# First experts: reading the second products' weights in place by a register of TensorE

### Which function is being tuned?

```python
# x: (2, 1024, 128); xn = layernorm(x) * ln_g + ln_b
logits = xn @ w_r.T + b_r                      # (tokens, 8)
top, who = top_k(logits, 2); share = softmax(top)
for e in who:                                   # the two experts of a token
    hid = gelu(xn @ W1[e] + b1[e])              # 128 -> 512
    x += share[e] * (hid @ W2[e] + b2[e])       # 512 -> 128
```

### What does the change do?

`down` reads the owner of its block into a register of TensorE and takes the second weights straight from `w2_all` at an address made from that register. GpSimd copies only the bias of each block, into 23 stages instead of 4. The biases of all 23 blocks of the first sequence are copied first; then GpSimd waits for the slots, issues the 16 scatters in a row, and weighs the gates behind them. The carved area of the old stages is kept in place, unused.

```diff
--- before.py
+++ after.py
@@ -2166,11 +2166,11 @@
             return view
 
         w2_all, b1_all, b2 = r.w2_all, r.b1_all, r.b2
-        w1, w2 = carve(P, STAGES, 512), carve(P, STAGES, 4 * D)
+        w1, _ = carve(P, STAGES, 512), carve(P, STAGES, 4 * D)
         gT = carve(E, N)
         x, xT = carve(P, RING, D), carve(P, 2, P)
         pre, hid = carve(P, 2, 4, P), carve(P, 2, 4, P)
-        b1 = sb("b1", [P, STAGES, 4])
+        b1 = sb("b1", [P, NB, 4])
         at[0] = 0
         qkv = carve(P, TILES, 3 * D)
         qk, av = carve(P, BUFS, H, H, HW), carve(P, 4, H, H, HW)
@@ -2196,7 +2196,7 @@
         x_in, y_out = [sem(f"x_in{k}") for k in range(RING)], [sem(f"y_out{k}") for k in range(4)]
         scattered = r.scattered
         gathered = [[sem(f"gathered{b}_{g}") for g in range(4)] for b in range(B)]
-        w2_staged = sem("w2_staged")
+        b1_staged = sem("b1_staged")
         x_turned, xT_ready, up_ready, pre_ready, hid_ready, down_ready, y_ready = (
             sem(k) for k in ("x_turned", "xT_ready", "up_ready", "pre_ready", "hid_ready", "down_ready", "y_ready"))
         gates_turned, gates_in, bias_ready, bias_added, xn_added = (
@@ -2269,10 +2269,9 @@
 
             def stage(n):
                 e = pool.value_load(r.owner[0:1, n // NB, n % NB:n % NB + 1], min_val=0, max_val=E - 1)
-                if n >= STAGES:
-                    pool.wait_ge(down_ready, n - STAGES + 1)
-                pool.tensor_copy(b1[:, n % STAGES, :].unsqueeze(1), b1_all[:, bass.ds(e, 1), :])
-                pool.tensor_copy(w2[:, n % STAGES, :].unsqueeze(1), w2_all[:, bass.ds(e, 1), :]).then_inc(w2_staged, 1)
+                if n >= NB:
+                    pool.wait_ge(pre_ready, n - NB + 1)
+                pool.tensor_copy(b1[:, n % NB, :].unsqueeze(1), b1_all[:, bass.ds(e, 1), :]).then_inc(b1_staged, 1)
 
             def offset(b):
                 hh = m.h[:, b * CH:(b + 1) * CH, :]
@@ -2292,13 +2291,10 @@
                 if n == 2:
                     second.power(pool)
                 stage(n)
-                if n == 12:
-                    pool.wait_ge(second.slot_in, 1)
-                if 12 <= n < 20:
-                    scatter(1, *jobs[2 * (n - 12)])
-                    scatter(1, *jobs[2 * (n - 12) + 1])
-                if n == 15:
-                    second.weigh(pool)
+            pool.wait_ge(second.slot_in, 1)
+            for t, k in jobs:
+                scatter(1, t, k)
+            second.weigh(pool)
             pool.wait_ge(second.owned, 1)
             for n in range(NB, ALL):
                 stage(n)
@@ -2341,12 +2337,14 @@
                 ins.then_inc(up_ready, 1)
 
             def down(n):
-                pe.wait_ge(w2_staged, n + 1)
+                if n == NB:
+                    pe.wait_ge(second.owned, 1)
+                e = pe.value_load(r.owner[0:1, n // NB, n % NB:n % NB + 1], min_val=0, max_val=E - 1)
                 pe.wait_ge(hid_ready, n + 1)
                 if n >= 2:
                     pe.wait_ge(y_ready, n - 1)
                 for c in range(4):
-                    ins = pe.matmul(ps_d[:, n % 2, 0:D], hid[:, n % 2, c, :], w2[:, n % STAGES, c * D:(c + 1) * D],
+                    ins = pe.matmul(ps_d[:, n % 2, 0:D], hid[:, n % 2, c, :], w2_all[:, bass.ds(e, 1), c * D:(c + 1) * D].rearrange("p e d -> p (e d)"),
                                     start=(c == 0), stop=(c == 3))
                 ins.then_inc(down_ready, 1)
 
@@ -2443,6 +2441,7 @@
                       .then_inc(wqkv_out, 1)
 
             spin(pe, m, ps[:, 4, :], 4)
+            pe.wait_ge(r.w2_in, 32)
             turn(0)
             turn(1)
             up(0)
@@ -2588,11 +2587,11 @@
         def _(dve):
             def bias(n):
                 dve.wait_ge(up_ready, n + 1)
-                dve.wait_ge(w2_staged, n + 1)
+                dve.wait_ge(b1_staged, n + 1)
                 if n >= 2:
                     dve.wait_ge(hid_ready, n - 1)
                 dve.tensor_tensor(pre[:, n % 2, :, :], ps_u[:, n % 2, :].rearrange("p (c s) -> p c s", c=4),
-                                  b1[:, n % STAGES, :].unsqueeze(2).broadcast_to([P, 4, P]), ALU.add).then_inc(pre_ready, 1)
+                                  b1[:, n % NB, :].unsqueeze(2).broadcast_to([P, 4, P]), ALU.add).then_inc(pre_ready, 1)
 
             def keep(n):
                 dve.wait_ge(down_ready, n + 1)
```

### Where does the old version spend its time?

The page is one execution under the profiler, slowest core; times in us unless marked ns, Lnnn a source line. Parts: engine busy times, 40 slices in busy tenths (PEclk is TensorE's granted clock), DMA queues, the critical chain, the costliest instruction groups (busy, mean ns, idle before and its releaser), DMA issues. The chain is left out here.

```text
span 1441.1 us, 29640 instructions
## 1 busy us (share of the span) xinstructions
PE 1124.6 (78%) x10464; PEld 789.2 (55%) x10464; DVE 1144.9 (79%) x2206; ACT 653.4 (45%) x1165; POOL 662.1 (46%) x578
## 2 busy tenths in 40 slices
PE   5878989999788987887777777777777776689770
PEld 3735665657578876744444444444444444577660
DVE  5666666655354689589999999999999998576994
ACT  4243434343343422155656565655555554202771
POOL 2033243335336662135555555555555555226244
PEclk9888999999899998999999999999999998788995
DMA  4090100010345610000000000000000000003882
GB/s 139 1 254 22 32 2 3 2 31 23 94 143 159 178 33 1 1 0 1 1 1 0 0 0 0 0 0 0 0 0 0 0 0 1 7 1 115 243 239 76
DMA packets 83654, 64.98 MB, mean 45 GB/s; under 512 B 14217, under 2 KB 74018, under 8 KB 83298
## 3 DMA queue, kind: packets, MB, share of 16 engines
q1 hardware_dynamic: 63138, 46.86, 11.6%
q0 software_dynamic: 4096, 8.40, 2.0%
q10 hardware_dynamic: 16320, 8.40, 2.0%
HBM read 43.70 MB, written 22.28 MB: 46 GB/s over the span
## 5 line engine op out<-in xcount | busy, mean ns | idle before, releaser
L1087 POOL TENSOR_TENSOR ta_ex<-ta_ex,ta_left 128x1024 f32<-128x1024 f32 x128 | 301.3, 2354 | 259.4 <-DVE ta_left L1136 259.4
L966 PE MATMUL ta_ps_t<-consts,ta_ex 128*128 128x128 f32 x1024 | 141.6, 282 | 150.8 <-POOL ta_ex L1087 148.7
L916 PE MATMUL ta_ps_s<-ta_kT,ta_qz 128*128 (+1 forms) x512 | 248.7, 610 | 0.4 <-ACT ta_ex L1018 0.4
L966 PEld LDWEIGHTS ta_ps_t<-consts,ta_ex 128*128 128x128 f32 x1024 | 112.1, 142 | 237.6 <-POOL ta_ex L1087 211.6
L1120 DVE MAX8 ta_top<-ta_ps_s 128x8 f32<-128x1024 f32 x128 | 156.5, 1223 | 5.2 <-PE ta_ps_s L916 5.2
L1126 DVE MATCH_REPLACE8 ta_left<-ta_etop,ta_ex 128x1024 f32<-128x1024 f32 x128 | 155.4, 1214 | 0.0
L1136 DVE MATCH_REPLACE8 ta_left<-ta_second,ta_left 128x1024 f32<-128x1024 f32 x128 | 155.3, 1214 | 0.0
L1131 DVE MAX8 ta_second<-ta_left 128x8 f32<-128x1024 f32 x128 | 155.3, 1214 | 0.0
L1018 ACT ACTIVATE ta_ex<-ta_ps_s,ta_ntop 128x1024 f32<-128x1024 f32 x128 | 140.3, 1096 | 0.0
L916 PEld LDWEIGHTS ta_ps_s<-ta_kT,ta_qz 128*128 128x128 f32 x512 | 89.5, 194 | 70.2 <-issue 66.6
L3222 ACT ACTIVATE l1h_score<-l1h_work 128x2048 f32<-128x2048 f32 (+1 forms) x40 | 68.4, 1710 | 106.3 <-PE l1h_work L3000 106.3
(11 more groups left out here) (699 smaller groups left out, 2491.8 us busy)
## 6 DMA issues: line engine op xcount, KB each, us to landing
l1f_arena<-in_L_ffn_W_dram SPq DMA_DIRECT2D x46, 256.0 KB, 3.2
l3e_packed<-l3f_packed SPq DMA_DIRECT2D x64, 160.0 KB, 3.4
l3f_rows<-l1f_zero SPq DMA_DIRECT2D x2, 2048.0 KB, 13.6
l3e_x<-l3f_rows SPq DMA_DIRECT2D x16, 256.0 KB, 4.1
l3e_outs<-l3e_y ACTq DMA_DIRECT2D x32, 128.0 KB, 3.4
l1f_rows<-l1f_zero SPq DMA_DIRECT2D x2, 1472.0 KB
l1f_arena<-l1f_rows SPq DMA_DIRECT2D x46, 64.0 KB, 2.9
l1e_outs<-l1e_y ACTq DMA_DIRECT2D x46, 64.0 KB
```

The source lines that it names most:

```text
L916: ins = pe.matmul(ps_s[:, i % 2, half * BANK:(half + 1) * BANK], qz[:, odd, h, :], kT[:, bass.ds(at.key0[i // PAIR] + half * BANK, BANK)], ...
L966: ins = pe.transpose(ps_t[:, j * P:(j + 1) * P], ex[:, i % 4, j * P:(j + 1) * P], m.ident)
L1087: pool.tensor_tensor(ex[:, i % 4, :], ex[:, i % 4, :], left[:, i % 4, :], ALU.subtract).then_inc(kept, 1)
```

### How fast was the old version?

| | before |
|---|---|
| median of 3 runs | 1441.29 us |
| the profiled execution's own time | 1442.87 us |
| its span | 1441.1 us |
| TensorE busy | 1124.6 us (78%) |
| VectorE busy | 1144.9 us (79%) |
| ScalarE busy | 653.4 us (45%) |
| GpSimd busy | 662.1 us (46%) |
| mean granted TensorE clock | 0.938 |
| `down` matmuls (L2349), 368 | 52.8 us busy, 13.6 us idle before them |

### What did the forecast say?

TensorE was taken to set the first-expert stage's pace wherever nothing waits, with GpSimd's scatters and weighing still delaying the gates. 1441.3 - 2.3 (stage, net) + 2 (register on TensorE's queue) = 1441.0 us, range 1433.5 to 1453.0.

### Faster or slower?

Run time stayed within half a per cent, down by 0.27%.

The changed kernel took 1436.59 us (median of 19 runs, 1431.93 to 1441.21) against 1440.02 us before (19 runs, 1437.59 to 1444.72): a ratio of 0.9973, 95% interval 0.9964 to 0.9981, or 3.9 us less (the medians alone differ by 3.4 us). The same kernel in a later session gave 0.998 (0.9965 to 0.9995), 2.9 us less. Differences between kernels are given from these ratios where nothing else is said.

The account below looks back on a forecast made before the run.

Parts of the forecast that it names:

- no change is likeliest: Whole kernel: 1441.0 us after 1441.3; chances faster 0.10, same 0.63, slower 0.27.
- The stall before block 13: First-expert stage, TensorE's first stall of 4.76 us: shrinks by 3.4 us; VectorE's slot chain, to 419.9, still delays the bias.
- The scatters start no sooner and cost 1.28 us each: GpSimd: 16 scatters from 420.15 to 440.7, weighing ends 441.6; TensorE reaches gate transposes about 434.5, waits 7 us.
- The half rate behind the new wait: TensorE after the gates wait: about 6 us of half rate; turn 23 at 447.0, 0.5 us lost after it.
- The register on TensorE's queue: Per block one owner load and four addresses, 0.86 us, mostly hidden; 0.04 us a block over 46 blocks: +2 us.
- strongest way to the other side: TensorE's queue not far enough ahead, each block waits 0.25 us for its register: +11.5 us, 1450.5 us; slower 0.27.

Follow-up runs that it names:

- slots two blocks sooner: Changed kernel with the second sequence's routing pulled forward (turn, logits, best, pick one block; counts, slots two), lifts of h behind: 1430.71 us, ratio 0.9945.
- slots sooner in the kernel before: Kernel before, weights still copied by GpSimd in its old order, with the second sequence's routing pulled forward by the same moves: 1436.68 us, ratio 0.9978.

### Why was the prediction right?

The forecast was "no change is likeliest", 1441.0 us, range 1433.5 to 1453.0. The measured time was 1436.59 us, ratio 0.9973: inside the range and within 0.5%, but 3.9 us faster where 0.3 us was forecast. The main cause of the outcome is that the change took one wait away and met the next: weights and biases no longer wait for GpSimd, but the gates and rows of the second sequence still come off a row of 16 scatters on GpSimd. Block 23, the first of the second sequence, is turned ("turn 23") 67.7 us behind the first block before and 63.1 us with the change, 4.6 us sooner. The new wait of 6.65 us and the 1.3 us that the half rate behind it costs took back 8.0 us; without them it would have been 12.6 us sooner (an estimate, the sum of the two). With 8 of the 16 scatters left out that wait was gone, block 23 was turned at 54.8 us, and the kernel took 0.9909 of the time before. With all 16 in place but started 4.8 us sooner it was turned at 57.0 us (ratio 0.9945).

- **The stall before block 13** was forecast to shrink by 3.4 us, since VectorE's slot chain still delays the bias. It went from 4.76 to 1.29 us, 3.5 us less. Right.
- **The scatters start no sooner and cost 1.28 us each, so the gates come at 441.6 and TensorE waits 7 us for them.** Measured: gates at 441.45, a wait of 6.65 us. Right, and it is the term that made the large change small. Putting the weighing ahead of the row did not help (1435.34 us, ratio 0.9967, the wait now 6.75 us for the rows); starting the row 4.8 us sooner did (0.9945).
- **The half rate behind the new wait was forecast at about 6 us. This term was mis-sized.** The granted clock by stretch, before (TensorE alone: stretch, its length, busy time with count, granted clock, DMA share, GB/s):

```profile
420.00:423.40 3.40, 0.00 (x0) 1.00 0.68 200
423.40:424.76 1.36, 0.00 (x0) 0.50 0.00 0
424.76:430.20 5.44, 5.43 (x25) 0.50 0.31 81
430.20:431.10 0.90, 0.90 (x10) 0.99 0.84 280
```

and after:

```profile
434.85:437.40 2.55, 0.01 (x1) 1.00 0.57 176
437.40:441.50 4.10, 0.00 (x0) 0.50 0.15 49
441.50:444.25 2.75, 2.75 (x14) 0.50 0.25 73
444.25:447.00 2.75, 2.75 (x26) 1.00 0.49 138
```

  The stretch at the lower level (1.2 GHz, clock 0.50) is 6.8 us long in both, from 423.4 to 430.2 and from 437.4 to 444.25, and each time the clock fell while TensorE stood. Before, TensorE stood through 1.4 us of it and worked through 5.4 us (not quite until 431.1, as the prediction read it). After, it stood through 4.1 us and worked through 2.75. So the half rate cost 1.3 us up to turn 23 (0.8 us on the gates' transposes, 0.5 us on the turn and the first products), where the forecast holds 2.6 us up to turn 23 (447.0 - 441.6 = 5.4 us for work that takes 2.8 us at the upper level) and 0.5 us behind it. The step that failed was to carry the length of the half rate over from one stall to another. Turn 23 came 4.6 us sooner instead of 2.8: 1.3 us of the difference is this, and about 0.5 us is that the gates were taken up 59.0 us behind the first turn, where the forecast puts 59.6.
- **The register on TensorE's queue was allowed 2 us.** It cost nothing that can be seen: with the load alone put into the kernel before, the ratio was 1.0 (0.9988 to 1.0013), and in the changed kernel a block without a wait takes 1.90 us as before. The parts were not as estimated either: a load holds the queue for 0.65 us and not 0.46, an address takes 0.046 us and not 0.10, and the errors nearly cancel. The loads do add up: with two a block took 2.23 us, with four 3.60 us, against 1.90 with one. The slope is 0.68 us a load ((3.60 - 2.23) / 2), which puts one load at 1.55 us for the queue (an estimate, if the line goes on), 0.35 us below what the array needs. Less the load and four addresses that leaves 0.69 us for the 17 pairs of weight load and matmul, for which the forecast had put 0.7 us without a row. The forecast's strongest way to the other side, a queue that cannot keep up, was thus half a load away: with one load more the kernel took 1443.2 us.
- **How the sum came out.** The half rate (1.3 and 0.5 us) and the register (2 us) were both put too high, together by 3.8 us, which is close to the 3.6 us between forecast and result. No change came true because the large terms, the stall, the row of scatters and the new wait, were right, and not because errors cancelled.
- **What ran ahead.** In the trace after, the load of a block begins at 466.6 us and its first weight load at 468.44; in between lie the second products of the block before, a turn and the first products of the next block, 17 pairs of weight load and matmul. The Trainium skill, page "Advanced Engine Details and Errata", section "Engine Queue Depths", gives TensorE's queue 64 entries; the 34 records here fit into it, and no run shows where it is full. The load is also no slower while the array runs at the lower clock: at 441.8 us, where the granted clock is 0.50, it took 306 ns and its register work 151 ns, against medians of 302 and 151 ns. The same page of the Trainium skill, section "Clock Domains", says that TensorE's sequencer is not behind the array's clock gate; the trace agrees.
- **Which part of the change gives what.** With the weights in place but GpSimd's old order and four bias stages, turn 23 came 3.7 us sooner than before and a stall of 4.3 us stayed (1437.59 us, ratio 0.9988, 0.9971 to 1.0005). The rest, 0.9 us at turn 23 and 1.6 us at the end of the stage, is the new order with its 23 bias stages.
- **What is open.** The stage is shorter by 5.2 and 5.0 us in the two profiles of the changed kernel, the kernel by 3.9 and 2.9 us. The intervals reach to 5.2 and 5.0 us, so there may be no gap. From the first matmul behind the stage (the projection) to the first MAX8 of the top-k stage the profiles of kernels that don't differ there take 112.9 (the changed one, twice), 114.5 (before) and 116.2 us (slots two blocks sooner; all others lie between), and the first turn itself lies between 377.7 and 382.5 us; nothing tried here tells what sets these.

### What carries over to other kernels?

When an engine's queue holds both copies that every block needs and a long row of other work, taking the copies out frees the blocks only until they reach what that row produces: work out the row's end and see which block asks for it first. If it then bounds the stage, the gain lies in starting the row sooner; moving the routing forward was worth 2.9 us with the copies in the queue, 6.1 us without (at turn 23), and with one block more and the weighing moved too the kernel came to 0.9908 of the time before. An operand address from a register is free on TensorE as long as the queue's work per block stays below the array's: here there was room for one load of 0.68 us, not for two.

### What did the runs show of the hardware that was not expected?

- After a stall of 4.76 us TensorE worked at the lower clock for 5.4 us, after one of 6.65 us for only 2.75, and after one of 2.85 us (slots two blocks sooner) not at all. After one of 2.34 us (slots sooner in the kernel before) the clock fell 0.9 us after the work had begun again and stayed low for 3.4 us. The length of a stall alone tells neither whether half rate follows nor for how long.
- A value loaded into a register by TensorE's queue costs twice what its TENSOR_LOAD row says: 0.302 us for the load, 0.151 and 0.018 for the register work, but 0.65 to 0.68 us per load in the queue.
- A loaded register makes an address that takes 46 ns (L2347), where the rows for the addresses of the logits (L916) show 101 ns; why they differ was not looked into.
